# Dynamic loop bounds, an earlier gather of parameters and a reordered start in a graph-attention kernel with class-sorted rows

## The chip, the cores and the metric

The kernel runs on one core of one Trainium2 chip. Five engines work side by side: TensorE (PE, matrix products), VectorE (DVE), ScalarE (ACT), GpSimd (POOL) and SyncE (SP, which only issues transfers here). The metric is the device time of the whole kernel in microseconds, the median of several runs. Times in a trace are counted from the start of the span, which runs from the first to the last instruction of one profiled execution.

## The reference: what is computed

```python
h = jnp.maximum(_layernorm(x, axis=-1), 0.0)          # x: 8192 x 256
h = h @ W1 + b1                                       # 256 -> 256
e = leaky_relu((h @ a1)[:, None] + (h @ a2)[None, :] + b2, 0.2)
attention = softmax(where(adj > 0, e, -1e12), axis=1) # adj: 8192 x 8192, int32
out = x + elu(attention @ h)
```

Of adj, 256 MB in int32, every row is read once. It is sparse and its weights are exponentials of a leaky relu: for a pair (i, j) exp(e) is one product of a factor of row i and a factor of column j where the argument is positive, and another such product where it is negative. So attention @ h becomes a product of a 0/1 mask with a table of scaled rows of h, one table for the positive branch (PLUS) and one for the negative (MINUS).

## The kernel before, in words

**Classes of rows.** A row i whose argument is positive for every j needs the PLUS table alone, one that is negative for every j the MINUS table alone, and the others need both. The kernel counts and sorts the 8192 rows into these classes, in 64 tiles of 128 rows: first tiles with PLUS alone (T < lists[0]), then mixed ones (lists[0] <= T < lists[1]), then MINUS alone. The two ends of the list are values that are computed on the chip (ends_i) and read by each engine into a register by `list_ends`. The code of the loops therefore tests the tile number against the registers.

**Stages.** First x is loaded in eleven parts by SP (`load_part`, four transfers each), VectorE makes mean and variance (`statistics`), ScalarE the relu, TensorE turns each chunk of 128 rows (`turn_chunk`, L1086) and multiplies with W1 (`project`, L1094), VectorE writes h (`store_h`, L668), GpSimd sums it (hsum). Two more columns of W1 hold W1 a1 and W1 a2; they are made by four products of VectorE (`attend`, L683, semaphore s_w), and two more make those of b1. The transfers of W1, a1, a2, b1 and b2 are issued by ScalarE (L496 to L500); hn, W1 and the others lie in the memory that adj_ring uses later. GpSimd writes constants at the start (L363 to L383).

Second come the tables and the sorting: VectorE classifies, counts, and builds one-hot matrices (L780 to L783) that TensorE multiplies (L1133, L1139) to give the sorted row numbers. In the meantime the PLUS table is made in sixteen groups of four chunks (TB = 4). ScalarE scales h by the column factor in fp32 (`scale`, L541 and L543), then copies it to fp16 as the high half (`high`, L547, semaphore s_hi). VectorE makes the low half, the rest times 4096 (`low_of`, L790, semaphore s_low). Six slots hold scaled groups up to group 11; group 12 on may write their high halves only when lows up to 11 are done, because four slots lie in the table's last quarter.

Third, the tiles. For each tile GpSimd gathers the adjacency rows in four quarters of 1 MB (`load_adj`, L417; each waits for VectorE's last mask of the tile before, of the same quarter), then, for a mixed tile only, five small gathers of its parameters (`parameters`, L428 and L432) whose landing it waits for in its queue (s_gather), then the rows of x (L442), and a store of the tile three before (L448). VectorE makes a 0/1 mask of each quarter (single: L860; mixed: L852 for PLUS, L857 for MINUS, after reading the parameters at L936), transposes it (`turn`, L887) into one of two slots, and adds, divides and finishes the tile two before (`tile_sum`, `numerator`, `result`). TensorE multiplies (L1153): 64 chunks, high and low, so 128 matmuls of 128x257 for a single tile and 256 for a mixed one. ScalarE copies its result (L582).

**The loops.** Tiles come in 32 pairs. TensorE has one nest for pairs of PLUS alone and a second for all others; VectorE has three nests (PLUS alone; pairs with both or mixed; MINUS alone). Each nest runs over all blocks of four pairs, and tests for each block and for each pair whether it is its own. A block or pair that is not its own is skipped by a branch over its code.

```python
            with pe.Fori(0, PAIRS // 4) as A:
                with pe.If(A * 8 + 1 < lists[0]):
                    with pe.Fori(0, 4) as i:
                        with pe.If((A * 4 + i) * 2 + 1 < lists[0]):
                            even_plus((A * 4 + i) * 2)
                            odd_plus((A * 4 + i) * 2 + 1)
            with pe.Fori(0, PAIRS // 4) as A:
                with pe.If(lists[0] < A * 8 + 8):
```

A tile of TensorE waits for its transposes (s_tlast or s_tfirst) and for the sum of the tile two before (s_sum). The first 16 tiles of VectorE (`STEPS // 2` pairs) have loops of their own, in which the MINUS table is made.

## Time and profile before

| what | value |
|---|---|
| median of 3 runs | 1149.37 us (1147.88 to 1150.03) |
| the profiled execution's own time | 1138.07 us |
| its span | 1136.4 us |
| mean granted TensorE clock | 0.958 of full |
| TensorE busy | 1047.1 us |
| VectorE busy | 799.9 us |
| GpSimd busy | 698.1 us |
| ScalarE busy | 228.3 us |

The profiled execution took 1138.07 us, 11.3 us less than the median of the runs. Busy times leave out branches, register loads and the issuing of transfers by SP and ScalarE. An idle stretch stands in brackets behind the instruction that ended it, with what released it; "issue" is time in which the engine waited for nothing that the profile shows, which includes an engine's own branches and loading of code. The stages in the trace: projection until 83.7 us, sorting and tables until about 156, then tile after tile.

### The profile page before, as it was taken

What the parts mean: (1) busy time and instruction counts of PE and PEld (TensorE: products, weight loads), DVE (VectorE), ACT (ScalarE), POOL (GpSimd) and SP (SyncE); (2) the same over time, 40 slices, a digit from 0 to 9 for tenths busy, and PEclk for the clock granted to TensorE, in tenths of its full rate; (3) what the DMA queues carried; (4) which work ended last, traced back from release to release, by engine and by line L of the source; (5) the groups of instructions that cost most, each with busy time, mean ns of one, the idle gap of its engine ahead of it and who ended that gap; (6) DMA issues with size and microseconds to landing.
All of it is one profiled execution on the core that took longest, in us unless ns stands there. A gap on an engine that the chain in (4) does not pass through costs nothing.

```text
span 1136.4 us, 25843 instructions
## 1 busy us (share of the span) xinstructions
PE 1047.1 (92%) x9067; PEld 920.5 (81%) x9067; DVE 799.9 (70%) x1343; ACT 228.3 (20%) x536; POOL 698.1 (61%) x684
## 2 busy tenths in 40 slices
PE   7994379999999999999999999999999985988997
PEld 6873368888888888888888888888888874767886
DVE  7868768887778777666666666666766643789753
ACT  5768642222222100000000000000000000000101
POOL 5660447776765667766666667666766643665741
PEclk8995689999999999999999999999999998889999
DMA  9500978888887888988888888888888851442860
GB/s 212 107 0 0 321 252 318 338 337 334 319 316 278 345 320 314 319 312 315 321 310 315 328 309 316 320 318 315 324 309 324 308 204 70 154 152 75 294 267 25
DMA packets 54270, 295.88 MB, mean 260 GB/s; under 512 B 8160, under 2 KB 17248, under 8 KB 21344
## 3 DMA queue, kind: packets, MB, share of 16 engines
q0 software_dynamic: 43488, 285.25, 68.1%
q1 hardware_dynamic: 9904, 9.64, 4.0%
q10 hardware_dynamic: 848, 0.66, 0.2%
q8 instruction: 12, 0.20, 0.1%
q14 instruction: 18, 0.15, 0.0%
HBM read 286.92 MB, written 8.59 MB: 260 GB/s over the span
## 4 chain that ended last, share of the span: by engine, by line
PE 76%; DVE 9%; issue 8%; POOL 2%; DMA 2%; DVEq 1%; ACT 1%; SPq 0%; POOLq 0%; ACTq 0%
PE acc L1153 70%; PE acc L1094 5%; DVE work L860 2%; DVE work L852 1%; PE acc L1086 1%; DVE work L857 1%; POOL adj_ring L417 1%; DVE work L887 1%; DVE tables L790 1%; DMA adj_ring<-in_adj,adj_idx_now 1%; POOL psi_in L428 1%; DMA tables<-in_x 0%; ACT scaled L541 0%; DMA gamma_in<-gamma_tbl,gamma_idx 0%; DVE work L780 0%
## 5 line engine op out<-in xcount | busy, mean ns | idle before, releaser
L1153 PE MATMUL acc<-tables,work 128*128 128x257 f16 x8576 | 955.9, 275 | 50.1 <-DVE work L887 36.4
L1153 PEld LDWEIGHTS acc<-tables,work 128*128 128x128 fp8e4 x8576 | 844.3, 99 | 161.8 <-issue 50.7
L417 POOL DMA_INDIRECT adj_ring<-in_adj,adj_idx_now x248 | 346.2, 1396 | 217.6 <-issue 75.7
L860 DVE TENSOR_SCALAR work<-adj_ring 128x2048 fp8e4<-128x2048 int32 x244 | 334.3, 1391 | 77.2 <-issue 54.3
L887 DVE STREAM_TRANSPOSE work<-work 128x512 uint32<-128x512 uint32 x268 | 187.5, 701 | 115.0 <-PE acc L1153 114.6
L448 POOL DMA_INDIRECT out<-late,out_idx_now x64 | 157.9, 2466 | 116.9 <-DVE late L929 109.1
L590 ACT ACTIVATE late<-late,rden 128x256 f32<-128x256 f32 x64 | 32.5, 508 | 533.1 <-DVE late L917 533.1
L582 ACT ACTIVATE late<-acc 128x257 f32<-128x257 f32 x64 | 24.5, 383 | 320.5 <-PE acc L1153 320.4
L442 POOL DMA_INDIRECT late<-in_x,x_idx_now x64 | 62.6, 978 | 29.0 <-issue 28.0
L925 DVE SCALAR_TENSOR_TENSOR late<-late 128x256 f32<-128x256 f32 x64 | 27.2, 425 | 65.6 <-ACT late L591 65.6
L1094 PE MATMUL acc<-adj_ring 128*128 128x258 f32 x256 | 68.1, 390 | 1.4 <-DVE adj_ring L683 1.4
L390 POOL TENSOR_TENSOR late<-late,tables 128x256 f32<-128x256 f32 x63 | 45.8, 727 | 22.9 <-DVE tables L668 12.1
L1094 PEld LDWEIGHTS acc<-adj_ring 128*128 128x128 f32 x256 | 45.0, 195 | 5.6 <-DVE adj_ring L683 1.8
L541 ACT ACTIVATE scaled<-tables,fac_low 128x256 f32 (+1 forms) x96 | 40.6, 494 | 2.1 <-DVE fac_low L732 1.3
L668 DVE SCALAR_TENSOR_TENSOR tables<-acc,late,adj_ring 128x258 f32<-128x258 f32 x64 | 30.7, 481 | 13.5 <-PE acc L1094 13.5
L790 DVE SCALAR_TENSOR_TENSOR tables<-tables,scaled 128x1028 f16<-128x1028 f16 (+1 forms) x24 | 29.5, 1228 | 8.5 <-ACT tables L547 8.4
L417 POOL DMA_INDIRECT adj_ring<-in_adj,adj_idx x8 | 13.8, 1725 | 34.5 <-DVE adj_idx L830 26.8
L522 ACT ACTIVATE adj_ring<-tables,late 128x256 f32<-128x256 f32 x64 | 32.0, 500 | 6.5 <-DVE late L654 6.5
L852 DVE SCALAR_TENSOR_TENSOR work<-adj_ring,psi_now,tau 128x2048 fp8e4<-128x2048 int32 x12 | 30.8, 2594 | 1.3 <-DVE gamma_low L938 1.3
L400 POOL COPY adj_idx_now<-adj_idx 128x4 uint32 (+1 forms) x62 | 31.4, 506 | 0.3
L591 ACT ACTIVATE late<-late,rden 128x256 f32<-128x256 f32 x64 | 31.5, 493 | 0.0
L905 DVE SCALAR_TENSOR_TENSOR late<-acc,late 128x257 f32<-128x257 f32 x61 | 23.8, 391 | 10.6 <-ACT late L582 10.1
(155 smaller groups left out, 411.0 us busy)
## 6 DMA issues: line engine op xcount, KB each, us to landing
tables<-in_x SPq DMA_DIRECT2D x24, 256.0 KB, 10.9
adj_ring<-in_adj,adj_idx_now POOLq DMA_INDIRECT x248, 9.0
tables<-in_x SPq DMA_DIRECT2D x12, 128.0 KB, 4.9
tau<-tau_tbl SPq DMA_DIRECT2D x4, 256.0 KB, 9.2
late<-in_x,x_idx_now POOLq DMA_INDIRECT x64, 8.3
out<-late,out_idx_now POOLq DMA_INDIRECT x64, 6.1
tables<-in_x SPq DMA_DIRECT2D x8, 64.0 KB, 3.7
adj_ring<-in_w ACTq DMA_DIRECT2D x1, 256.0 KB, 3.3
```

The costliest lines, as they stand in the source:

```text
L390: nc.gpsimd.tensor_tensor(hsum, hsum, h32[:, m, 0:F], ALU.add).then_inc(s_hs, 1)
L417: nc.gpsimd.indirect_dma_start(adj_ring[:, g, :], None, adj_rows, bass.IndirectOffsetOnAxis(ap=rows, axis=0))\
L442: nc.gpsimd.indirect_dma_start(xt[:, b, :], None, x, bass.IndirectOffsetOnAxis(ap=x_idx_now[:, b:b + 1], axis=0))\
L448: nc.gpsimd.indirect_dma_start(out, bass.IndirectOffsetOnAxis(ap=out_idx_now[:, b:b + 1], axis=0), ot[:, b, :], None)\
L541: nc.scalar.activation(dst[:, k, 0:F], h32[:, m0 + k, 0:F], ACT.Copy, scale=fac_low[:, c, bass.ds(m0 + k, 1)])
L590: nc.scalar.activation(ex, parts[:, b, 0, 0:F], ACT.Exp, scale=rden[:, :])
L790: nc.vector.scalar_tensor_tensor(out=tables[:, c, bass.ds(m0, TB), LOW, 0:FD], in0=tables[:, c, bass.ds(m0, TB), HIGH, 0:FD], scalar=-LOW_ ...
L852: nc.vector.scalar_tensor_tensor(out=dst, in0=src, scalar=psi_now[:, g:g + 1], in1=tau[:, :].rearrange("p (e w) -> p e w", e=PACK), op0=AL ...
L860: nc.vector.tensor_scalar(dst, src, 0, None, ALU.is_gt, saturate=False).then_inc(s_last, 1)
L887: nc.vector.transpose(turned[:, where, :, R * g:R * g + R, :].rearrange("p b r e -> p b (r e)").bitcast(U32), masks[:, g, :, :].rearrange( ...
L1094: last = nc.tensor.matmul(bank[RING + k % RING][:, 0:FE], hnT[:, k % RING, a, :], w1_sb[:, a, :], start=(a == 0), stop=(a == KK - 1))
L1153: last = nc.tensor.matmul(acc[b][where][a][:, 0:FD], turned[:, slot_, m % PB, :, m // PB], tables[:, c, m, a, 0:FD], start=(m == 0), stop= ...
```

## The change

1. Two more values, the number of PLUS pairs (pairs_i, counted for TensorE from pair 0 and for VectorE from pair 8), are computed by VectorE and read into a register by TensorE and VectorE (`plus_pairs`). The nests of blocks become two plain loops, from 0 to that number and from it to the end. VectorE's third nest (MINUS alone) goes; its pairs are run by the general `pair`.
2. GpSimd gathers the parameters of a mixed tile ahead of its adjacency rows.
3. SP issues W1, a1, a2 behind the first part of x, and b1, b2 behind the third; ScalarE issues none. VectorE makes the first four products ahead of statistics(1) and (2). GpSimd's later constants wait for s_w.
4. In groups 7, 9, 11, 13 and 15 VectorE makes the high half too. VectorE makes lows 2 to 5 (not 2 and 3) ahead of the If on the list, and the later lows are moved up by two.

```diff
+    HIGH_BY_DVE = (7, 9, 11, 13, 15)
...
+        def plus_pairs(eng, least):
+
+            return eng.value_load(pairs_i[0:1, least:least + 1], min_val=0, max_val=(PAIRS, PAIRS - STEPS // 2)[least])
...
             load_part(0)
-            for u in range(1, GROUPS):
+            sp.dma_start(w1_sb[:, :, 0:F], w1.rearrange("(a k) f -> k a f", a=KK)).then_inc(s_weights, 16)
+            sp.dma_start(a_bc[:, 0, :], a1.rearrange("(o f) -> o f", o=1).broadcast_to((P, F))).then_inc(s_weights, 16)
+            sp.dma_start(a_bc[:, 1, :], a2.rearrange("(o f) -> o f", o=1).broadcast_to((P, F))).then_inc(s_weights, 16)
+            load_part(1)
+            load_part(2)
+            sp.dma_start(b_bc[:, 0:F], b1.rearrange("(o f) -> o f", o=1).broadcast_to((P, F))).then_inc(s_const, 16)
+            sp.dma_start(b2_bc[:, :], b2.rearrange("(o f) -> o f", o=1).broadcast_to((P, 1))).then_inc(s_const, 16)
+            for u in range(3, GROUPS):
                 load_part(u)
...
             done(nc.gpsimd.memset(work[:, 4896:5152], 1.0))
+            pool.wait_ge(s_w, 1)
...
                     set_out(T, b, with_x, with_out[b], G)
+                    parameters(T, b)
                     load_adj(T, b)
-                    parameters(T, b)
...
-                high(slot_of_group(j), PLUS, j * TB)
+                if j in HIGH_BY_DVE:
+                    act.sem_inc(s_hi, 1)
+                else:
+                    high(slot_of_group(j), PLUS, j * TB)
...
-            statistics(1)
             dve.wait_ge(s_weights, 48)
             put(attend(0, 0, w1_sb[:, 0, 0:F], w1_sb[:, 0, F:F + 1]))
...
+            statistics(1)
+            statistics(2)
             dve.wait_ge(s_const, 32)
...
             def plus_low(j):
+                if j in HIGH_BY_DVE:
+                    dve.wait_ge(s_hi, j + 1)
+                    nc.vector.tensor_scalar(tables[:, PLUS, j * TB:(j + 1) * TB, HIGH, 0:FD], slot_of_group(j),
+                                            1.0 / LOW_SCALE, None, ALU.mult).then_inc(s_odd, 1)
+                    dve.wait_ge(s_odd, HIGH_BY_DVE.index(j) + 1)
                 low_of(slot_of_group(j), PLUS, j * TB, j + 1)
...
+            put(nc.vector.tensor_scalar(pairs_f[:, 0:1], full2[:, 0:1], 0.5, -0.25, ALU.mult, ALU.add))
...
+            link(nc.vector.tensor_scalar(pairs_f[:, 1:2], pairs_f[:, 0:1], ROUND, -ROUND, ALU.add, ALU.add))
+            put(nc.vector.tensor_copy(pairs_i[:, 0:1], pairs_f[:, 1:2]))
+            link(nc.vector.tensor_scalar(pairs_i[:, 1:2], pairs_f[:, 1:2], -float(STEPS // 2), 0.0, ALU.add, ALU.max))
...
             lists = list_ends(dve)
-            plus_low(2)
-            plus_low(3)
+            plus_end = plus_pairs(dve, 1)
+            for j in range(2, 6):
+                plus_low(j)
...
+            with dve.If(0 < plus_end):
+                with dve.Fori(0, plus_end) as i:
+                    single_pair(i + STEPS // 2, plus_sum)
+            with dve.If(plus_end < PAIRS - STEPS // 2):
+                with dve.Fori(plus_end, PAIRS - STEPS // 2) as i:
+                    pair(i + STEPS // 2)
...
+            with pe.If(0 < plus_end):
+                with pe.Fori(0, plus_end) as G:
+                    even_plus(G * 2)
+                    odd_plus(G * 2 + 1)
+            with pe.If(plus_end < PAIRS):
+                with pe.Fori(plus_end, PAIRS) as G:
+                    even(G * 2)
+                    odd(G * 2 + 1)
```

The two pairs of plain loops at the end take the place of the nests.

## Rows read from the trace of the kernel before

**Rows 1.** The page: busy time; costliest groups; transfers with us to landing
```profile
PE 1047.1 (92%) x9067; PEld 920.5 (81%) x9067; DVE 799.9 (70%) x1343; ACT 228.3 (20%) x536; POOL 698.1 (61%) x684
...
L860 DVE TENSOR_SCALAR work<-adj_ring 128x2048 fp8e4<-128x2048 int32 x244 | 334.3, 1391 | 77.2 <-issue 54.3
...
L852 DVE SCALAR_TENSOR_TENSOR work<-adj_ring,psi_now,tau 128x2048 fp8e4<-128x2048 int32 x12 | 30.8, 2594 | 1.3 <-DVE gamma_low L938 1.3
...
adj_ring<-in_adj,adj_idx_now POOLq DMA_INDIRECT x248, 9.0
```

**Rows 2.** Timeline of ScalarE: start, duration, instruction, idle before and its releaser
```profile
819.71 0.38 ACT L582 ACTIVATE late<-acc 128x257 f32<-128x257 f32 x1 [6.74 <-PE acc L1153]
833.79 0.39 ACT L582 ACTIVATE late<-acc 128x257 f32<-128x257 f32 x1 [6.79 <-PE acc L1153]
```

**Rows 3.** Timeline of all engines around tile 56
```profile
925.52 2.64 DVE L860 TENSOR_SCALAR work<-adj_ring 128x2048 fp8e4<-128x2048 int32 x2 [13.12 <-issue]
...
944.84 15.82 PE L1153 MATMUL acc<-tables,work 128*128 128x257 f16 x128 [12.53 <-issue]
```

**Rows 4.** Timeline of all engines, mixed tiles 57, 58 and 59
```profile
968.63 29.94 PE L1153 MATMUL acc<-tables,work 128*128 128x257 f16 x256 [7.97 <-DVE work L887]
971.67 2.46 POOL L417 DMA_INDIRECT adj_ring<-in_adj,adj_idx_now  x1 [19.43 <-DVE work L857]
...
987.31 0.94 POOL L432 DMA_INDIRECT gamma_in<-gamma_tbl,gamma_idx  x1 [0.30 <-issue]
989.95 0.17 DVE L936 COPY psi_now<-psi_in 128x4 f32<-128x4 f32 x1 [6.54 <-POOLq L436]
...
992.01 4.81 POOL L448 DMA_INDIRECT out<-late,out_idx_now  x1 [0.30 <-issue]
...
1003.76 6.49 PE L1153 MATMUL acc<-tables,work 128*128 128x257 f16 x32 [5.18 <-DVE work L887]
...
1025.48 5.19 DVE L852 SCALAR_TENSOR_TENSOR work<-adj_ring,psi_now,tau 128x2048 fp8e4<-128x2048 int32 x2 [0.45 <-DVE gamma_low L938]
...
1039.30 58.15 PE L1153 MATMUL acc<-tables,work 128*128 128x257 f16 x512 [4.42 <-DVE work L887]
```

**Rows 5.** Timeline of all engines around tile 62
```profile
1091.29 2.65 DVE L860 TENSOR_SCALAR work<-adj_ring 128x2048 fp8e4<-128x2048 int32 x2 [8.82 <-issue]
...
1099.61 28.32 PE L1153 MATMUL acc<-tables,work 128*128 128x257 f16 x256 [2.16 <-DVE work L887]
```

**Rows 6.** TensorE in one stretch: busy (count), granted clock, DMA share, GB/s
```profile
1003.00:1009.00 6.00, 5.24 (x25) 0.50 0.00 0
```

**Rows 7.** The chain of waits around tile 56: start, length, what
```profile
913.59 5.28 issue
...
933.69 11.15 issue
```

**Rows 8.** The start: timeline, one SP issue of the chain, VectorE 20 to 30
```profile
6.86 1.53 POOL L379 IOTA work<- 128x256 f16 x1
...
7.00 1.42 DVE L654 TENSOR_SCALAR late<-late 128x2 f32<-128x2 f32 x1
...
11.64 2.09 PE L1094 MATMUL acc<-adj_ring 128*128 128x258 f32 x4 [1.36 <-DVE adj_ring L683]
...
1.29 0.41 SPq L333
...
20.00:30.00 10.00, 10.00 (x57) 8.51 (x56) 9.67 (x39) 7.55 (x22) 6.41 (x10) 1.00 1.13 222
```

**Rows 9.** The tables: chain of waits (two rows), then timeline rows
```profile
116.66 2.88 issue
...
131.71 5.68 DVE tables L790 x5
...
137.48 1.07 ACT L547 ACTIVATE tables<-scaled 128x1028 f16<-128x1028 f32 x1 [5.58 <-DVE tables L790]
...
96.11 0.48 DVE L783 TENSOR_SCALAR adj_ring<-tau,quad_row 128x1024 f16<-128x1024 f16 x1
```

More of the change, by code:

```diff
@@ L209, in adjacency_attention @@
         ends_i = sb("ends_i", [P, 2], I32)
+        pairs_i = sb("pairs_i", [P, 2], I32)
+        pairs_f = sb("pairs_f", [P, 2], F32)
         psi_in = sb("psi_in", [P, 2, QUADS], F32)
@@ L271, in adjacency_attention @@
         s_hi = sem("s_hi")
+        s_odd = sem("s_odd")
         s_low = sem("s_low")
@@ L495, in _ @@
             nc.scalar.activation(flag[:, :], eps_col[:, :], ACT.Sqrt)
-            act.dma_start(w1_sb[:, :, 0:F], w1.rearrange("(a k) f -> k a f", a=KK)).then_inc(s_weights, 16)
-            act.dma_start(a_bc[:, 0, :], a1.rearrange("(o f) -> o f", o=1).broadcast_to((P, F))).then_inc(s_weights, 16)
-            act.dma_start(a_bc[:, 1, :], a2.rearrange("(o f) -> o f", o=1).broadcast_to((P, F))).then_inc(s_weights, 16)
-            act.dma_start(b_bc[:, 0:F], b1.rearrange("(o f) -> o f", o=1).broadcast_to((P, F))).then_inc(s_const, 16)
-            act.dma_start(b2_bc[:, :], b2.rearrange("(o f) -> o f", o=1).broadcast_to((P, 1))).then_inc(s_const, 16)
             def deviation(u):
@@ L695, in _ @@
             link(nc.vector.tensor_tensor(b_bc[:, F:F + 1], b_bc[:, F:F + 1], b2_bc[:, :], ALU.add))
-            statistics(2)
             for u in range(GROUPS):
@@ L1016, in _ @@
             with dve.If(lists[0] < STEPS):
-                for j in range(4, STEPS):
+                for j in range(6, STEPS):
                     plus_low(j)
@@ L1035, in _ @@
                     if g < QUADS - 1:
-                        plus_low(4 + g)
-                for j in range(7, STEPS):
+                        plus_low(6 + g)
+                for j in range(9, STEPS):
                     plus_low(j)
@@ L1052, in _ @@
                     minus_low(CH - HG + b * TB, b, STEPS + STEPS - 1 + b)
-            with dve.Fori(STEPS // 8, PAIRS // 4) as A:
-                with dve.If(A * 8 + 1 < lists[0]):
-                    with dve.Fori(0, 4) as i:
-                        with dve.If((A * 4 + i) * 2 + 1 < lists[0]):
-                            single_pair(A * 4 + i, plus_sum)
-            with dve.Fori(STEPS // 8, PAIRS // 4) as A:
-                with dve.If((lists[0] < A * 8 + 8) & (A * 8 < lists[1] + 2)):
-                    with dve.Fori(0, 4) as i:
-                        with dve.If((lists[0] < (A * 4 + i) * 2 + 2) & ((A * 4 + i) * 2 < lists[1] + 2)):
-                            pair(A * 4 + i)
-            with dve.Fori(STEPS // 8, PAIRS // 4) as A:
-                with dve.If(lists[1] + 1 < A * 8 + 6):
-                    with dve.Fori(0, 4) as i:
-                        with dve.If(lists[1] + 1 < (A * 4 + i) * 2):
-                            single_pair(A * 4 + i, minus_sum)
+            with dve.If(0 < plus_end):
[4 more added lines that the diff above has]
+                    pair(i + STEPS // 2)
             for b in range(2):
@@ L1148, in _ @@
             lists = list_ends(pe)
+            plus_end = plus_pairs(pe, 0)
             def matmuls(b, where, slot_, c, some):
@@ L1213, in odd_plus @@
                 pe.sem_inc(s_mfirst, 1)
-            with pe.Fori(0, PAIRS // 4) as A:
-                with pe.If(A * 8 + 1 < lists[0]):
-                    with pe.Fori(0, 4) as i:
-                        with pe.If((A * 4 + i) * 2 + 1 < lists[0]):
-                            even_plus((A * 4 + i) * 2)
-                            odd_plus((A * 4 + i) * 2 + 1)
-            with pe.Fori(0, PAIRS // 4) as A:
-                with pe.If(lists[0] < A * 8 + 8):
-                    with pe.Fori(0, 4) as i:
-                        with pe.If(lists[0] < (A * 4 + i) * 2 + 2):
-                            even((A * 4 + i) * 2)
-                            odd((A * 4 + i) * 2 + 1)
+            with pe.If(0 < plus_end):
[6 more added lines that the diff above has]
+                    odd(G * 2 + 1)
 def kernel(x, adj, L0_gnn_W1, L0_gnn_b1, L0_gnn_a1, L0_gnn_a2, L0_gnn_b2):
```

## The prediction

> **What bounds the kernel now.** I read the page first: TensorE is busy 92% of the span, VectorE 70%, GpSimd 61% [rows 1]. That says that only idle or slow stretches of TensorE can be won, and that nothing placed under its busy stretch counts. So I looked for its gaps. In the long middle there are none: the copies of acc at L582, one per tile, come exactly 14.08 us apart, also over tiles 47 and 48, where the nested loops go from one block of four pairs to the next [rows 2]. The loops that the change removes cost nothing there.
>
> The gaps lie at the two ends. From the masks (244 single ones at L860, 12 mixed ones at L852 [rows 1], four to a tile) and their order the list has 57 plus tiles and 60 as its second end: tiles 57, 58, 59 are mixed, 56 and 60 to 63 are single. Tile 55 ends at 932.3. The eleven runs of 128 matmuls that follow (0.110 us each, 154.9 us) take until 1127.9, 195.6 us: 40.7 us are lost. Five gaps hold 32.3 of them: 12.53 before tile 56 [rows 3], then 7.97 before 57, 5.18 before 58 and 4.42 before 59 [rows 4], and 2.16 before 62 [rows 5]. The rest is the clock: after such a gap it is granted at half (1.2 of 2.4 GHz) for some us [rows 6]. 128 matmuls took 15.82 us instead of 14.08 after the first gap [rows 3], 32 took 6.49 instead of 3.52 before 1009, and 512 took 58.15 instead of 56.32 after 1039 [rows 4]; after the short gap of 2.16 us, 256 took 28.32 instead of 28.16 [rows 5].
>
> Then the chain of waits says what each gap waits for. Before 56 VectorE has all four transposes out by 933.69 and TensorE still issues nothing for 11.15 us [rows 7]: that is its own walk through the skipped loop bodies, eight blocks that it enters or skips. VectorE pays the same kind of toll, 5.28 us for the first jump [rows 7], and its masks of tile 56 start only at 925.52, 13.12 us after the last result [rows 3]. Before 58 and 59 VectorE waits for the mixed parameters: GpSimd issues them behind the four adjacency gathers, the last at 987.31, and VectorE can read them at 989.95 [rows 4].
>
> **The change, part by part.**
>
> *Start.* The weights are issued by SP right behind the first four pieces of x, and VectorE makes the a1 and a2 columns before statistics(1). GpSimd's later constants wait for s_w: today a count iota of 1.53 us holds a tiny tensor_scalar of VectorE for 1.42 us [rows 8]. Without that, statistics(0) end near 7.1 us, the four products near 9.0, so the first projection can start some 2.5 us before today's 11.64 [rows 8]. SP's issues move: each takes about 0.4 us [rows 8], three stand ahead of the second part of x and two more ahead of its fourth, so the second part lands about 1 us later, and b1, now behind fifteen issues, some 4 us later than from ScalarE's queue. VectorE, 9.67 of 10 us busy between 20 and 30 [rows 8], has to store h at the same pace as today and its queue now has statistics(2) ahead of the b1 products, so it can't give TensorE all 2.5. I take a gain of 1.5, between a loss of 0.5 (b1 is late, or the moved iota holds another small instruction) and 2.5.
>
> *Tables.* New on VectorE's path: four tiny instructions before the first list count (0.4 us) and a register load (0.5). The new high halves (128x1028, fp32 to fp16) are not in the trace. Bounds: 0.48 for a tensor_scalar of 1024 fp16, and 1.14 for the low half of the same size (5.68 for five). Nearest is L860, also one 4-byte source: 1391 ns for 2048 elements [rows 1], so 0.70 for 1028 [rows 9]. With 0.1 for the wait on s_odd, groups 7, 9 and 11 put 3 x 0.8 before group 12, where ScalarE waits 5.58 us for VectorE today [rows 9], so ScalarE gets nothing from them. Behind 12 ScalarE sets the pace: groups 13 and 15 save 1.07 each there and cost 0.8 each. Lows 4 and 5 now stand before the If of the list. Today VectorE is idle 2.88 us there after low 3 [rows 9]; its jump was begun while lows 2 and 3 still ran. Two more lows cover about 2.4 of it. Sum: -0.4 - 0.5 - 4 x 0.8 + 2.14 + 2.4 = a gain of 0.4. With 0.48 a gain of 1.3; with 1.14 and no cover a loss of 3.7. Tile 0's masks start about as late as today; TensorE waits there for tables anyway.
>
> *The walk before tile 56.* plus_end is 28 on TensorE and 20 on VectorE. One loop falls through into the next. VectorE's one far jump (5.28) plus an Else gives masks from about 919, turned by 928, before tile 55 ends at 932.3; so VectorE drops out. TensorE keeps about one of eight entries, 12.53 / 8 = 1.6, and after so short a gap the clock stays. Gain 12.53 + 1.74 - 1.6 = 12.7. Ends: 14.3 (nothing left), and 7 (a jump as dear as VectorE's 5.28, and the clock loss too). The gap of 7.97 before 57 is VectorE turning quarters only when the slot is free [rows 4]; it stays, with its clock loss.
>
> *Parameters ahead of the adjacency gathers.* For tiles 57 and 58 they run early under TensorE's work. VectorE then starts tile 58 near 985 instead of 989.95; TensorE began 13.8 us after that read (1003.76) [rows 4], so now at 998.8, and it is free at 998.6: the gap of 5.18 goes, and so do its 2.97 of slow clock. What is late next: tile 59. GpSimd now has five small gathers and a copy of a mixed tile in the same queue ahead of the four adjacency gathers, while VectorE runs tile 58's masks. A gather takes 0.94 us when VectorE is quiet (987.31), 2.46 at 971.67 beside a mask of L857, and a store begun beside two masks took 4.81 (992.01) [rows 4]: it comes through when the masks end. So about one small gather per mask of some 3.1 us, from 991 on, with one pair of masks back to back: the parameters are in near 1010, after tile 58's first minus mask (1001) that alone gated the adjacency gather till now. An adjacency gather lands about 8 to 9 us after its issue [rows 1], so tile 59's first mask is at 1018.5 instead of 1025.48, and TensorE starts 13.8 later, at 1032.3, with tile 58 done at 1027: a gap of 5.3, and 2.4 for the clock. Against 1039.30 + 1.83 this gains 6.4. Ends: 3 (each gather waits longer) and 13.5 (they are not held at all, both gaps go).
>
> By the Trainium skill, SBUF — State Buffer, section on which engines interfere, a VectorE instruction with two SBUF inputs takes only the read side from GpSimd, and descriptor writing is inferred to need the write side; the masks at L852 and L857 are such instructions. By that rule the five gathers would slip through and the gain of this part would be the 13.5. The rows of 2.46 and 4.81 us speak against it.
>
> *Before tile 62.* VectorE's 8.82 us of skipping ends in a gap of 2.16 and 0.16 slow [rows 5]. The loop just goes on to pair 31: gain 2.3, or 0.
>
> Sum: 1.5 + 0.4 + 12.7 + 6.4 + 2.3 = 23.3 us. The profiled execution took 1138.07 (span 1136.4 and 1.7 around it), so 1114.8 in its terms. It is 11.3 under the median of the runs, 1149.37; I know no reason that touches one kernel only, so I subtract from the median: 1126.1.
>
> **Rivals.** *The parameters hide fully*: as above but 13.5 in the fourth part, a gain of 30.4, 1119.0. For it: the gathers are small, and some of VectorE's instructions between masks leave room. Against it: the stretched rows. Chance 0.14 (0.08 of it for the skill's rule).
>
> *Far jumps stay dear*: the new loops enter code that was never run; TensorE and VectorE pay 5 us or more at pair 28, the high halves are slow: 7 + 3 - 2 + 1 + 2.3 = 11.3 gained, 1138.1. For it: the 5.28. Against: TensorE passes all loop ends in the middle without loss. Chance 0.19.
>
> *Slower: the one long loop shows its back edge.* If each of the 27 turns of TensorE's plus loop cost one such entry, 1.6 us, that is 43 us, 20 more than is won: 1169. It decides from 0.86 us per turn. For it: the jump back is over a whole pair's code, and the price of jumps is seen at 933. Against it: the inner loop jumps back over the same code today, three times in four, and the tiles stay 14.08 apart. Chance 0.06. The Trainium skill, Runtime: NRT & Kernel Launch, section on instruction fetch mechanics, says that a taken branch out of the window of loaded code stalls for a fetch; by that rule alone this rival would be the likeliest, and the rows of 14.08 show such jumps hidden.
>
> *The wait moves to the front*: b1 late, VectorE late by the high halves and all the rest as forecast: -0.5 - 3.7 + 21.4 = 17.2, 1132.2. Chance 0.09.
>
> **The numbers.** The forecast itself has 0.5 within 4 us (1122 to 1130); 0.02 is left for a change that does nothing measurable. A measurement of this kernel can tell about 0.2% (2.3 us) from no change. Faster 0.92, same 0.02, slower 0.06. The range takes in the hidden and the dear case: 1116 to 1138.
>
> **What would show it.** The copies at L582 of tiles 54 and 55 and the first matmul of 56 less than 3 us after 55's end (right), over 6 (wrong). VectorE's first mask of 56 before 922. psi gathers of 59 stretched to over 2 us each and its first adjacency gather after, not before, VectorE's minus masks; if they read 0.94 us each, the hidden case is true. No gap before 58 and 62. The high halves at 0.70 us. The first projection near 9 us, and its last near 82.2 instead of 83.7. L582 further apart than 14.08 in the middle would make the prediction wrong.

## The result and the profile after

The changed kernel takes 1113.52 us (median of 4 runs, 1112.94 to 1117.27), the kernel before beside it 1148.62 us (median of 4 runs, 1137.01 to 1150.03). The ratio is 0.972, with a 95% interval of 0.966 to 0.979. That is 35.1 us faster. The forecast was 23.3 us and 1126.1; the median lies 2.5 us below the low end of the stated range.

The two profiled executions lie closer together: 1112.94 us (span 1111.3) against 1138.07 us (span 1136.4), so 25.1 us, where the forecast in those terms was 1114.8. The prediction therefore has to answer two questions: are the five terms right, and where do the other 10 us between the medians come from?

The page of the changed kernel: busy times, two of the costliest groups (busy, mean ns, idle before), and the gathers of adjacency rows with their us to landing.

```profile
PE 1041.6 (94%) x9067; PEld 917.1 (83%) x9067; DVE 803.4 (72%) x1352; ACT 223.5 (20%) x531; POOL 678.6 (61%) x684
...
L1168 PE MATMUL acc<-tables,work 128*128 128x257 f16 x8576 | 951.9, 274 | 29.1 <-DVE work L910 29.1
...
L883 DVE TENSOR_SCALAR work<-adj_ring 128x2048 fp8e4<-128x2048 int32 x244 | 333.9, 1383 | 85.9 <-DMA adj_ring<-in_adj,adj_idx_now 58.4
...
adj_ring<-in_adj,adj_idx_now POOLq DMA_INDIRECT x248, 8.6
```

TensorE is busy as long as before, to within 6 us [rows 1], and all of the idle time of its tile products now waits for transposes (L910); none is "issue" any more. The timeline of TensorE in the changed kernel, from within tile 52 to the end (the first row ends with tile 56):

```profile
884.79 60.66 PE L1168 MATMUL acc<-tables,work 128*128 128x257 f16 x550
953.44 58.46 PE L1168 MATMUL acc<-tables,work 128*128 128x257 f16 x512 [7.99 <-DVE work L910]
1016.12 86.01 PE L1168 MATMUL acc<-tables,work 128*128 128x257 f16 x768 [4.22 <-DVE work L910]
```

Two gaps are left of five. Tile 56 follows tile 55 without a gap [rows 3]. Tile 57 still waits 7.99 us: VectorE has made two of its masks by 939.94 and can turn the first only when TensorE has freed the slot:

```profile
945.60 0.71 DVE L910 STREAM_TRANSPOSE work<-work 128x512 uint32<-128x512 uint32 x1 [5.66 <-PE acc L1168]
```

Tile 58 follows 57 without a gap, 59 waits 4.22, and 60 to 63 follow without one [rows 4, 5]. VectorE's first mask of tile 56 comes 1.63 us after its last result, not 13.12 after [rows 3]:

```profile
912.98 2.66 DVE L883 TENSOR_SCALAR work<-adj_ring 128x2048 fp8e4<-128x2048 int32 x2 [1.63 <-issue]
```

ScalarE's copies of acc, two in a row, the second being that of tile 55:

```profile
917.33 0.39 ACT L595 ACTIVATE late<-acc 128x257 f32<-128x257 f32 x1 [6.90 <-PE acc L1168]
...
931.41 0.39 ACT L595 ACTIVATE late<-acc 128x257 f32<-128x257 f32 x1 [6.89 <-PE acc L1168]
```

They are still 14.08 us apart [rows 2]: 27 turns of one long loop show no back edge at all.

GpSimd and VectorE of the changed kernel while tile 58's masks are made and tile 59's gathers issued:

```profile
970.19 5.22 DVE L875 SCALAR_TENSOR_TENSOR work<-adj_ring,psi_now,tau 128x2048 fp8e4<-128x2048 int32 x2 [0.44 <-DVE gamma_low L961]
970.27 5.14 POOL L423 COPY out_idx_now<-row_idx 128x1 uint32 x1
...
978.71 1.00 POOL L444 DMA_INDIRECT psi_in<-psi_tbl,adj_idx_now  x1
...
980.01 2.48 POOL L444 DMA_INDIRECT psi_in<-psi_tbl,adj_idx_now  x1 [0.31 <-issue]
...
982.79 0.94 POOL L444 DMA_INDIRECT psi_in<-psi_tbl,adj_idx_now  x1 [0.30 <-issue]
983.15 5.03 DVE L880 SCALAR_TENSOR_TENSOR work<-adj_ring,work 128x2048 fp8e4<-128x2048 int32 x2
984.04 4.92 POOL L444 DMA_INDIRECT psi_in<-psi_tbl,adj_idx_now  x1 [0.30 <-issue]
...
989.27 2.78 POOL L448 DMA_INDIRECT gamma_in<-gamma_tbl,gamma_idx  x1 [0.31 <-issue]
...
995.16 0.94 POOL L433 DMA_INDIRECT adj_ring<-in_adj,adj_idx_now  x1 [3.12 <-DVE work L880]
...
1001.00 2.70 DVE L875 SCALAR_TENSOR_TENSOR work<-adj_ring,psi_now,tau 128x2048 fp8e4<-128x2048 int32 x1 [1.96 <-DMA adj_ring<-in_adj,adj_idx_now]
```

A copy of one column ends with the pair of masks that it began beside (975.41), and the fourth psi gather ends just behind its pair (988.96, the pair 988.18). The five small gathers take from 978.71 to 992.05, and the first adjacency gather of tile 59 is issued only at 995.16. The timeline puts the 3.12 us before it down to VectorE's mask; the chain of waits shows the landing of the last small gather, at 993.52, and some issuing after it:

```profile
989.27 4.25 DMA gamma_in<-gamma_tbl,gamma_idx
```

The start and the tables, changed kernel, rows of all engines:

```profile
8.57 1.14 PE L1108 MATMUL acc<-adj_ring 128*128 128x258 f32 x4 [1.45 <-DVE adj_ring L696]
...
10.91 1.41 DVE L659 BATCH_NORM_STATS2 late<-tables 128x6 f32<-128x256 f32 x4 [1.24 <-DMA tables<-in_x]
...
13.04 0.51 ACT L532 ACTIVATE adj_ring<-tables,late 128x256 f32<-128x256 f32 x1 [1.71 <-DVE late L667]
13.05 1.53 POOL L395 IOTA work<- 128x256 f16 x1
...
13.60 0.44 PE L1100 MATMUL acc<-work,adj_ring 128*128 128x128 f32 x2 [1.53 <-ACT adj_ring L532]
...
82.87 0.49 DVE L681 SCALAR_TENSOR_TENSOR tables<-acc,late,adj_ring 128x258 f32<-128x258 f32 x1 [0.39 <-PE acc L1108]
...
120.38 1.38 DVE L883 TENSOR_SCALAR work<-adj_ring 128x2048 fp8e4<-128x2048 int32 x1 [1.33 <-issue]
...
125.60 0.66 DVE L810 TENSOR_SCALAR tables<-scaled 128x1028 f16<-128x1028 f32 x1
```

The first projection starts 3.07 us earlier than before [rows 8]; of that 0.85 us are left at the last h (82.87, where it was 83.72 before).

**Where the 25.1 us come from.** TensorE's last matmul ends at 1102.13 instead of 1127.93, 25.8 earlier. In order of time: tile 54's copy is 0.94 earlier (start and tables together); tile 57's matmuls are 15.19 earlier, so the walk before tile 56 gives 14.25; tile 59's are 23.18 earlier, so the parameters give 7.99, and 0.30 more in slow clock behind it (86.01 for 768 matmuls is 1.53 over six times 14.08, it was 1.83 [rows 4]); the rest, 2.32, is tile 62. The tail behind the last matmul is 0.7 longer. "Slow clock" is a difference of durations here; the clock granted to TensorE from 1016 to 1026, right behind the gap, was 0.85 of full on average, and 1.00 from 1003 to 1009 and from 900 to 930.

### The profile page after: what moved, and what is told of

Its sections match the earlier page's. It is cut to its first block, busy times and chain, and to the rows that moved or that the text cites. A ratio compares the mean times of both kernels' runs of the same rounds, so it can differ in the third digit from the quotient of the medians.

```text
span 1111.3 us, 25647 instructions
## 1 busy us (share of the span) xinstructions
PE 1041.6 (94%) x9067; PEld 917.1 (83%) x9067; DVE 803.4 (72%) x1352; ACT 223.5 (20%) x531; POOL 678.6 (61%) x684
## 4 chain that ended last, share of the span: by engine, by line
PE 84%; DVE 7%; issue 3%; DMA 2%; POOL 2%; SPq 1%; ACT 1%; DVEq 0%; POOLq 0%; ACTq 0%
PE acc L1168 79%; PE acc L1108 4%; DVE tables L803 1%; PE acc L1100 1%; SPq L341 1%; DVE work L883 1%; POOL psi_in L444 1%; DMA adj_ring<-in_adj,adj_idx_now 1%; DVE work L875 1%; DVE work L880 1%; DMA tables<-in_x 1%; DVE work L910 1%; POOL out_idx_now L423 0%; ACT scaled L551 0%; DVE work L793 0%
## 5 line engine op out<-in xcount | busy, mean ns | idle before, releaser
L433 POOL DMA_INDIRECT adj_ring<-in_adj,adj_idx_now x248 | 323.4, 1304 | 222.2 <-issue 135.2
L910 DVE STREAM_TRANSPOSE work<-work 128x512 uint32<-128x512 uint32 x268 | 186.7, 698 | 85.1 <-PE acc L1168 84.7
L464 POOL DMA_INDIRECT out<-late,out_idx_now x64 | 150.7, 2354 | 109.0 <-DVE late L952 99.8
L458 POOL DMA_INDIRECT late<-in_x,x_idx_now x64 | 65.1, 1017 | 19.5 <-issue 18.9
L433 POOL DMA_INDIRECT adj_ring<-in_adj,adj_idx x8 | 11.4, 1430 | 38.1 <-DVE adj_idx L852 27.1
L880 DVE SCALAR_TENSOR_TENSOR work<-adj_ring,work 128x2048 fp8e4<-128x2048 int32 x12 | 30.5, 2570 | 0.0
```

The costliest lines, as they stand in the source:

```text
L433: nc.gpsimd.indirect_dma_start(adj_ring[:, g, :], None, adj_rows, bass.IndirectOffsetOnAxis(ap=rows, axis=0))\
L458: nc.gpsimd.indirect_dma_start(xt[:, b, :], None, x, bass.IndirectOffsetOnAxis(ap=x_idx_now[:, b:b + 1], axis=0))\
L464: nc.gpsimd.indirect_dma_start(out, bass.IndirectOffsetOnAxis(ap=out_idx_now[:, b:b + 1], axis=0), ot[:, b, :], None)\
L880: nc.vector.scalar_tensor_tensor(out=dst, in0=src, scalar=0.0, in1=dst, op0=ALU.is_gt, op1=ALU.subtract, saturate=False).then_inc(s_last, 1)
L910: nc.vector.transpose(turned[:, where, :, R * g:R * g + R, :].rearrange("p b r e -> p b (r e)").bitcast(U32), masks[:, g, :, :].rearrange( ...
```

## The experiments

Each of them changes the changed kernel in one place, if nothing else is said, and is timed beside the kernel before. Times are medians. Kernels timed together ran on one chip, and the kernel before ran beside each group. The changed kernel itself was timed in the first two groups only (1113.52 and 1113.82 us; both kinds of nests and the order of the parameters were timed with the second). For all other experiments the difference to it goes across chips, and one of about 1 us is not firm. A ratio to the kernel before is loose where that kernel's runs fall on two levels (below): for three of the experiments (the start, the high halves, the lows) its interval reaches past 0.98, and whether they are 2% faster than the kernel before stays unclear.

**The changed kernel again, and the kernel before again.** The first question was the 10 us. No edit in either.

> The changed kernel once more, beside the kernel before on the same chip, to see how far the gap between the two medians (35.1 us) and the gap between the two profiled executions (25.1 us) come from the runs themselves. Theory: what the traces show (25.8 us up to TensorE's last matmul) is the whole gain, and executions of the kernel before spread over 12 us (1137 to 1150) for a reason outside the four parts. Rival: the unprofiled runs of the kernel before really lose some 10 us more in its skipped loop bodies, so the two medians stay 33 to 36 us apart. By the theory some runs of before are near 1137 and the fast ones are 25 us above the changed kernel.

1113.82 us (1113.15 to 1114.94); the kernel before beside it 1148.73 (1147.11 to 1149.23, 7 runs). Ratio 0.970 (0.969 to 0.972). The medians are really 35 us apart, and the kernel before was never near 1138 there. In the three later groups it was: 1138 to 1140 in some runs, 1147 to 1150 in others, and one run between (1142.48). So the kernel before has two levels. To see what makes them it was profiled again.

> The kernel before, profiled once more, because its executions come at two levels, near 1139 and near 1148, and the nests of TensorE alone spread over 8.5 us (1129 to 1138). Theory (the walk through skipped blocks is what varies, the rest of the kernel does not): if this execution is near 1148, its gap before tile 56 is 20 to 24 us instead of 12.5 or the one before tile 62 larger by as much, with all other stages within 1 us of the first trace. Rival (the whole kernel is slower at the upper level, by clock or memory): the tiles in the middle are further apart than 14.08 us.

This profiled execution took 1147.52 us (span 1145.8), 9.4 more than the profiled execution that the prediction was made from. Its TensorE timeline around tile 56, and then its chain of waits:

```profile
954.31 16.03 PE L1153 MATMUL acc<-tables,work 128*128 128x257 f16 x128 [22.11 <-issue]
```

```profile
933.90 20.41 issue
```

VectorE has its transposes out at 933.90, as before (933.69 [rows 7]), and its own first mask of tile 56 comes at 925.73 (925.52 [rows 3]). TensorE alone walks 22.11 us where it walked 12.53. That is 9.58 us, against 9.4 of span. ScalarE's copies in the middle are 14.08 us apart here too (805.51, 819.59, 833.67), so the rival, a kernel that is slower as a whole, is out. Behind the walk not everything stays within the 1 us that was expected:

```profile
1049.06 58.66 PE L1153 MATMUL acc<-tables,work 128*128 128x257 f16 x512 [6.17 <-DVE work L887]
```

The gap before tile 59 is 1.75 us longer (4.42 [rows 4]), while tile 58's matmuls lose 1.46 less to the clock (29.66 us for 256, 31.12 in the first execution) and the gap before 62 is 0.83 shorter (1.33); the differences nearly cancel. The walk through the same skipped blocks cost 12.53 us in one profiled execution and 22.11 in the other, and the change removes it whichever it is. So the rival of the first experiment is the case, the runs lose some 10 us more in the skipped bodies, and its theory is refuted: 25.1 + 9.6 = 34.7, against 35.1 between the medians. Why it has two amounts the trace doesn't say: between 925 and 960 it shows five transfers of instructions in this execution and four in the other, but four in the changed kernel too.

**TensorE's nests put back.**

```diff
-            with pe.If(0 < plus_end):
-                with pe.Fori(0, plus_end) as G:
...
+            with pe.Fori(0, PAIRS // 4) as A:
+                with pe.If(A * 8 + 1 < lists[0]):
...
+            with pe.Fori(0, PAIRS // 4) as A:
+                with pe.If(lists[0] < A * 8 + 8):
...
```

> Only TensorE gets its two nests of blocks back. Theory (TensorE's own walk through skipped bodies was the stall before tile 56): a gap of 11 to 13 us comes back between tile 55 and 56, with the slow clock behind it, so 13 to 15 us more than the changed kernel (about 1127); VectorE has tile 56's transposes out long before. Rival (it was VectorE's late masks that held tile 56): the gap is under 3 us and the time stays within 3 us of the changed kernel.

1131.06 us (1129.4 to 1137.89), ratio 0.986 (0.982 to 0.990); span 1130.6. TensorE before tile 56 (timeline), and the chain:

```profile
947.33 15.98 PE L1168 MATMUL acc<-tables,work 128*128 128x257 f16 x128 [13.06 <-issue]
```

```profile
934.27 13.06 issue
```

The walk and its slow clock are back, 13.06 + 1.90, with VectorE on the new loops. VectorE's transposes of tile 56 are out long before, at 925.67, so it is not VectorE that TensorE waits for. These 15.0 us are what was expected (13 to 15); the medians differ by more, 17.2. In the profiled execution the span is 19.3 us above the changed kernel: 2.9 more arise up to the end of tile 55, and 1.4 behind tile 56, nearly all of it slow clock from tile 59 on (87.34 for 768 matmuls, 86.01 in the changed kernel). One of its four runs took 1137.89, the other three took 1129.4 to 1132.25: with TensorE's nests the long level is back too, as far as one run can say.

**VectorE's nests put back.**

```diff
-            with dve.If(0 < plus_end):
-                with dve.Fori(0, plus_end) as i:
-                    single_pair(i + STEPS // 2, plus_sum)
...
+            with dve.Fori(STEPS // 8, PAIRS // 4) as A:
+                with dve.If(lists[1] + 1 < A * 8 + 6):
+                    with dve.Fori(0, 4) as i:
+                        with dve.If(lists[1] + 1 < (A * 4 + i) * 2):
+                            single_pair(A * 4 + i, minus_sum)
```

> Only VectorE gets its three nests back. Theory: VectorE's masks of tile 56 come 13 us after its last result again, its last transpose 1.4 us after TensorE is free, and tile 62 waits 2.2 us: 3 to 5 us more than the changed kernel. Rival (VectorE's walk carries most of the gain): 10 us or more.

1121.14 us (1117.2 to 1122.5), ratio 0.976 (0.973 to 0.978). TensorE's timeline:

```profile
934.63 14.26 PE L1177 MATMUL acc<-tables,work 128*128 128x257 f16 x128 [1.95 <-DVE work L910]
...
986.89 28.32 PE L1177 MATMUL acc<-tables,work 128*128 128x257 f16 x256 [0.24 <-DVE work L910]
...
1079.73 29.80 PE L1177 MATMUL acc<-tables,work 128*128 128x257 f16 x256 [3.29 <-DVE work L910]
```

VectorE's walk shows as 1.95 before tile 56, where TensorE's own walk used to cover it, and as 3.29 + 1.64 of slow clock before tile 62, where it was 2.16 + 0.16 [rows 5]. It costs 7.3 us in the medians, where 3 to 5 were expected: the gap before 62 with its clock is 4.9 us, not 2.2, and 1.3 more arise before tile 55 ends. So VectorE stands next in line behind TensorE's walk, and that it drops out there, as the prediction had it, rests on its own new loops.

**The parameters behind the adjacency rows again.**

```diff
-                    parameters(T, b)
                     load_adj(T, b)
+                    parameters(T, b)
```

> Only the order on GpSimd is undone: adjacency gathers first, then the parameters. Theory: gaps of 5.2 us before tile 58 and 4.4 before tile 59 come back with 4.8 us of half clock, against 4.2 and 1.5 now, so 8 us more than the changed kernel (about 1121), the rest of the trace alike. Rival (the parameters hide and the order does not matter once the walk is gone): within 2 us of the changed kernel.

1122.76 us (1122.35 to 1123.14), ratio 0.978 (0.976 to 0.979), 9 us over the changed kernel. TensorE:

```profile
989.92 29.99 PE L1168 MATMUL acc<-tables,work 128*128 128x257 f16 x256 [4.54 <-DVE work L910]
1025.77 87.22 PE L1168 MATMUL acc<-tables,work 128*128 128x257 f16 x768 [5.86 <-DVE work L910]
```

Both gaps are back, 4.54 + 1.83 of clock before 58 and 5.86 (4.22 in the changed kernel) before 59. This part is worth 8 to 9 us, not 6.4; 8 had been expected here.

**The wait for the landing moved behind the adjacency gathers.** The theory: tile 59's adjacency gathers wait for the small gathers' landing.

```diff
                     parameters(T, b)
                     load_adj(T, b)
+                    settled(T)
```

(`settled` is the wait for s_gather, taken out of `parameters`.)

> A step beyond the change: GpSimd still issues a mixed tile's five small gathers ahead of the adjacency gathers, but waits for their landing behind them. Theory (tile 59 is late because its first adjacency gather is issued at 995.2, after the wait for the parameters): that gather is issued at 992.3, the first mask starts about 2 us earlier, the gap of 4.2 us before tile 59 falls to about 2 and with it 1.5 us of half clock: 2 to 4 us less than the changed kernel. Rival (the adjacency gathers are held by VectorE's masks anyway): no change.

1112.25 us (1111.84 to 1114.07), ratio 0.974 (0.968 to 0.979). The first adjacency gather of tile 59 on GpSimd, then TensorE's tile 59:

```profile
992.55 2.78 POOL L433 DMA_INDIRECT adj_ring<-in_adj,adj_idx_now  x1 [0.30 <-issue]
```

```profile
1015.33 86.26 PE L1175 MATMUL acc<-tables,work 128*128 128x257 f16 x768 [3.48 <-DVE work L917]
```

It is issued 2.6 us sooner, but beside a mask it takes 2.78 instead of 0.94. The gap shrinks by 0.74 only, where a fall to about 2 was expected, and the time by 1.3 to 1.6 instead of 2 to 4. The landing did hold the issue for 2.6 us; taking that wait away wins little, because the gather then meets a mask.

**The small gathers a whole tile ahead**, from index columns of their own, issued behind tile T's adjacency gathers for tile T + 1.

```diff
+                    settled(T)
                     load_adj(T, b)
+                    if not last or b == 0:
+                        parameters(T + 1, 1 - b)
...
```

> A step beyond the change: the parameters of tile T+1 are gathered right behind tile T's adjacency gathers, ahead of the rows of x and the store, with index copies of their own. Theory (tile 59 is late because its small gathers were held by tile 58's masks, and the adjacency gathers stood behind them): three of the five small gathers fall into the 4 us between the last mask of one tile and the first of the next, all are in before the first minus mask is done, tile 59's adjacency rows are gathered 6 us earlier, the gap of 4.2 us before tile 59 falls under 1.5 us and its half clock goes: 4 to 5.5 us less than the changed kernel (about 1108.5). Rival (VectorE itself is too slow for tile 59, adjacency or not): less than 1.5 us is won.

1109.77 us (1109.18 to 1110.8), ratio 0.969 (0.964 to 0.975). Rows of GpSimd, then TensorE:

```profile
972.28 4.80 POOL L445 DMA_INDIRECT psi_in<-psi_tbl,psi_idx  x1 [0.30 <-issue]
977.38 2.82 POOL L448 DMA_INDIRECT gamma_in<-gamma_tbl,gamma_idx  x1 [0.30 <-issue]
...
991.42 1.60 POOL L434 DMA_INDIRECT adj_ring<-in_adj,adj_idx_now  x1 [2.06 <-issue]
```

```profile
1014.33 84.64 PE L1179 MATMUL acc<-tables,work 128*128 128x257 f16 x768 [1.61 <-DVE work L921]
```

The small gathers are still stretched by masks, but they are off the path now. The adjacency gather goes out 3.7 us sooner (6 were expected), the gap is 1.61, and 3.8 to 4.1 us are won, where a gap under 1.5 and 4 to 5.5 us were expected. With it goes the slow clock: 84.64 for 768 matmuls, against 86.01.

**The start put back**: the weights from ScalarE's queue, the products of VectorE behind statistics(1), the constants of GpSimd without a wait.

```diff
-            pool.wait_ge(s_w, 1)
...
+            statistics(1)
             dve.wait_ge(s_weights, 48)
...
-            statistics(1)
-            statistics(2)
             dve.wait_ge(s_const, 32)
...
```

> Only the start is undone (ScalarE issues the weights, statistics(1) ahead of the products, GpSimd's constants at once). By the stages of the two traces: the projection ends 0.85 us later (83.7 instead of 82.9), the whole 0.9 us longer than the changed kernel. Rival (the start is worth what it moved the first projection, 3.1 us): the whole is 3 us longer.

1115.07 us (1114.66 to 1115.55), ratio 0.976 (0.971 to 0.981). Its last h is written at 83.44 (82.87 in the changed kernel), tile 59 starts at 1016.62 (1016.12), and the rest of the 1.8 us of span is slow clock behind it (87.41 for 768 matmuls). The ten other profiled kernels that keep the new start write that h at 82.63 to 84.67. So the start's own gain, 0.6 here, is smaller than the spread between kernels that share it. The medians differ by 1.3 to 1.6 us across chips, nearer to the 0.9 expected than to the rival's 3. The size stays open.

**ScalarE makes all high halves again.**

```diff
-    HIGH_BY_DVE = (7, 9, 11, 13, 15)
+    HIGH_BY_DVE = ()
```

> Only the five high halves go back to ScalarE. By the sum: VectorE saves 5 x 0.8 us, of which 3 lie before group 12; ScalarE needs 1.07 more for each of groups 13 and 15. The start of tile 1 on TensorE moves by -3.2 + 2.14 = 1.1 us earlier. Rival: the high halves on VectorE pay, and tile 1 starts 1 us or more later without them.

1115.87 us (1115.37 to 1116.95), ratio 0.977 (0.971 to 0.982), some 2 us slower. But its VectorE stalls at a place that has nothing to do with high halves: behind the first mask of tile 0, before its transpose. Timeline and chain:

```profile
125.64 0.71 DVE L910 STREAM_TRANSPOSE work<-work 128x512 uint32<-128x512 uint32 x1 [3.40 <-issue]
```

```profile
122.24 3.33 issue
```

Nothing is waited for there that the profile shows. The edit also takes five high halves with their waits out of VectorE's stream, and so moves all code behind them. That is a theory, and it can be tried: let ScalarE make the high halves, but keep the waits and one instruction in each of their places.

```diff
                 if j in HIGH_BY_DVE:
                     dve.wait_ge(s_hi, j + 1)
-                    nc.vector.tensor_scalar(tables[:, PLUS, j * TB:(j + 1) * TB, HIGH, 0:FD], slot_of_group(j),
-                                            1.0 / LOW_SCALE, None, ALU.mult).then_inc(s_odd, 1)
+                    dve.sem_inc(s_odd, 1)
```

> The five high halves are made by ScalarE again, and in VectorE's code each of the five instructions is replaced by a semaphore increment, so that all later code keeps its place. Without that filler VectorE stood still for 3.4 us behind tile 0's first mask with nothing to wait for. Theory (that stall is a load of code whose place in the run shifted by five instructions; the sum of the high halves was right): no such stall, TensorE starts tile 1 about 1 us earlier than the changed kernel (near 154.5), total 1112 to 1113.5. Rival (high halves on VectorE really save 2 us): tile 1 starts near 157.5 again, total near 1116.

1112.95 us (1112.37 to 1113.29), ratio 0.972 (0.966 to 0.977). The stall is gone:

```profile
122.39 0.71 DVE L906 STREAM_TRANSPOSE work<-work 128x512 uint32<-128x512 uint32 x1
```

The start of tile 1 on TensorE without the filler, and with it:

```profile
157.67 790.55 PE L1168 MATMUL acc<-tables,work 128*128 128x257 f16 x7168 [5.05 <-DVE work L910]
```

```profile
154.69 790.84 PE L1164 MATMUL acc<-tables,work 128*128 128x257 f16 x7168 [6.52 <-DVE work L906]
```

In two executions of the changed kernel it is 154.95 and 155.53. So the high halves on VectorE win nothing by themselves, and the 2 us lost without them come back with the filler alone. All four runs without it (1115.37 to 1116.95) lie above all four with it (1112.37 to 1113.29), on two chips. What VectorE executes up to the stall is the same in both kernels: groups 7 to 15, whose increments and waits are the only difference, come behind it in the Else that runs, and ahead of it only in the body of the If, which is skipped. So the stall hangs on where the code lies, and not on what ran before it. What the engine does in these 3.4 us no row names.

**Only lows 2 and 3 ahead of the If.**

```diff
-            for j in range(2, 6):
+            for j in range(2, 4):
                 plus_low(j)
...
```

The later lows move down by two again.

> Only lows 4 and 5 go back behind the If on the list. Theory (VectorE's jump is hidden by the lows that stand before it): VectorE idles 2.4 us more before tile 0's first mask, and tile 1 starts 2.4 us later. Rival (the idle time was a wait for tile 0's adjacency rows): tile 1 starts within 0.5 us of the changed kernel.

1115.99 us (1115.39 to 1117.54), ratio 0.977 (0.971 to 0.982). VectorE's first mask of tile 0:

```profile
120.96 1.38 DVE L883 TENSOR_SCALAR work<-adj_ring 128x2048 fp8e4<-128x2048 int32 x1 [3.57 <-issue]
```

With two lows queued ahead of the branch it is 3.57 us (3.43 and 3.75 in the two executions of the kernel before). With four it is 1.33 in the changed kernel, but 1.25 to 2.07 over all eleven profiled kernels that have four. So two more lows cover 1.5 to 2.3 us. The medians differ by 2.2 to 2.5 us and tile 1 starts 2.4 to 3.0 us later (157.90), of which 0.65 to 0.77 stand at the last h already. The cover is about as large as forecast, at most.

**The two with the lowest times, together**: the small gathers a tile ahead, and the filler with the high halves on ScalarE.

> The two kernels that did best together: parameters of tile T+1 gathered behind tile T's adjacency gathers, and the high halves made by ScalarE with the filler that keeps VectorE's code in place. Theory (the two act at different places and add): the start of tile 1 up to 1 us earlier, the gap before tile 59 at 1.6 us, 3.9 us from the one and 0 to 1 from the other below the changed kernel, so 1108.5 to 1110. Rival (the early start is taken back, as in the kernel with the filler alone): the same time as with the parameters alone, 1109.8.

1108.79 us (1108.16 to 1111.09), ratio 0.969 (0.965 to 0.973) to the kernel before at 1147.57. This is the lowest of all, 4.7 us under the changed kernel and within what was expected. Against the small gathers ahead alone (1109.77, runs 1109.18 to 1110.8) it is 1.0 us lower, on another chip and with runs that overlap, so that the filler adds anything is not shown. TensorE's last two stretches:

```profile
952.56 58.33 PE L1175 MATMUL acc<-tables,work 128*128 128x257 f16 x512 [7.98 <-DVE work L917]
1012.76 84.64 PE L1175 MATMUL acc<-tables,work 128*128 128x257 f16 x768 [1.87 <-DVE work L917]
```

The largest gap left is the 7.98 us before tile 57, where VectorE can turn quarters only when a slot is free.

## Why the prediction was right or wrong

- **What bounds the kernel**: right. The five gaps of TensorE were all that there was to win; the long middle did not move.
- **The sum in the terms of the profiled execution**: 23.3 us against 25.1. Here errors offset one another in part: start and tables brought 1.0 us less than forecast, the walk 1.55 and the parameters 1.6 to 1.9 more, the tail took 0.7.
- **The base of the sum**: wrong, and this is the costly step. The prediction took the 11.3 us between the profiled execution and the median for something that both kernels have ("I know no reason that touches one kernel only"). It sat in the very walk that the change removes: 12.53 us in one execution, 22.11 in another. Of the 11.8 us that the forecast of the gain lacks, 9.6 are this. What the prediction had in hand was a profiled execution outside the interval of the runs, and a term of 12.5 us with no visible cause other than "issue"; a term like that should have had a high end above its measured size.
- **Start**: 1.5 was forecast; start and tables together gave 0.94 (0.85 seen at the last h). The first projection came at 8.57, as said, but TensorE waits 1.53 us again until 13.60, for a relu of ScalarE that had waited 1.71 us for VectorE's statistics, and those had waited 1.24 us for the third part of x (the row at 10.91). That transfer stands behind three transfers of weights in SP's queue now, and most of the 1.53 us is a wait for it. The kernel before shows no wait there; it comes to the same statistics 1.6 us later. The prediction had the parts of x about 1 us later, but took VectorE's queue for what limits the gain. GpSimd's moved iota of 1.53 us begins at 13.05, when that relu is running, so it is not the cause.
- **Tables**: the sum of 0.4 was near (about 0.1), its parts less so. The high half takes 0.66 to 0.70 us, as estimated from L860's mean. The lows ahead of the If give 1.5 to 2.3 of their 2.4. The high halves were credited with 2.1 and charged with 3.2, though the text names five at 0.8, which makes 4.0 and turns the sum into a loss of 0.4. With the filler and without them tile 1 starts 0.3 to 0.8 us sooner, not 1.1, and the whole is no slower. That taking them out costs 2 us elsewhere the prediction did not think of.
- **The walk before tile 56**: mechanism right, size at its upper end. The remaining gap of 1.6 did not appear; 14.25 of the stated 14.3 was won. VectorE's mask came at 912.98, not 919: it has no 5.28 us jump left.
- **The gap before 57**: right, it stayed, 7.99 after 7.97.
- **The parameters**: the mechanism was right up to the issue. The masks hold three of the small gathers (2.48, 4.92, 2.78), and the first adjacency gather follows them. But two of the four psi gathers took 1.00 and 0.94, where the prediction looked for over 2 us each. Moved by the 15.2 us that the kernel is ahead there, "in near 1010" is 994.8, and the measured issue is 995.16. Then the transfer was mis-sized: 5.8 us to the first mask instead of 8.5, less 1.3 that masks and turns took longer. The gap is 4.22 instead of 5.3 and its slow clock 1.53 instead of 2.4: 8.0 to 8.3 instead of 6.4.
- **The rule on ports**, from the Trainium skill, SBUF — State Buffer, section Who interferes with whom: by its inference on the writing of descriptors the five gathers would have slipped through. The rows of 2.48, 4.92 and 2.78 us, beside 0.94 between masks, speak against that here. The GpSimd copy of one column that takes 5.14 under a pair of masks does not: by the same section a VectorE instruction with two SBUF inputs holds a GpSimd instruction that reads SBUF, and a copy reads it, so there the trace agrees.
- **Before tile 62**: right, 2.32 against 2.3.
- **The slower rival**, a visible back edge of the long loop: refuted by copies 14.08 us apart, through 27 turns. The Trainium skill, Runtime: NRT & Kernel Launch, on instruction fetch mechanics, says that a taken branch out of the loaded window stalls for a fetch. Between TensorE's turns no such stall shows; at the branch ahead of tile 0 VectorE idles 3.57 us with two lows queued, and two more lows cover 1.5 to 2.3 of it. Rule and rows would agree if work queued ahead of a branch hides the fetch. That reading fits all rows here, but no run shows a fetch as the cause.

Still open: why the walk has two lengths, and what exactly in the place of the code makes or removes the 3.4 us at tile 0's first transpose. That both are loading of code fits "issue" and a stall that goes when instructions are put back; it was not measured by itself.

## What to carry to other kernels

When the profiled execution lies outside the runs, first ask which idle stretch could differ between executions; here it was a stretch of "issue", and the change that removes it wins its long form too. Issue small indirect gathers a tile ahead, so that nothing waits when long VectorE masks stretch them: taking away the wait for their landing alone won 1.3 to 1.6 us here, issuing them a tile ahead 3.8 to 4.1. And before an edit in a long straight stream is judged by its time, repeat it with fillers that keep the number of instructions.

## What was not expected of the hardware

- Skipped code on TensorE costs 12.5 or 22.1 us in different executions of the same kernel, with VectorE's times up to there the same to 0.2 us.
- Taking the five high halves out of VectorE's stream produced a stall of 3.4 us elsewhere, and a filler in each of five places, with the waits kept, removed it.
- A GpSimd copy of one column of 128 takes 5.14 us when begun beside a pair of VectorE masks with two inputs in memory; alone it takes 0.2. Masks with one input hold GpSimd too: a copy of four columns begun at 913.19 beside the pair at 912.98 took 2.49 us, against 0.20 at 970.02 between masks.
- After a gap of 1.61 or 1.87 us 768 matmuls took 84.64, against 84.48 at six times 14.08; after gaps of 4.1 to 4.5 us they took 86.0 to 87.4.
